# A conditioned transformer block on eight cores: new engine orders in attention, and the second norm taken tile by tile

## What was changed

The order of instructions is changed on all five engines, and with it the order of the ring's uses.

- The value weights are loaded ahead of the late conditioning weights; the attention gates and second modulation are spread ahead of the fc2 weights.
- The last passes of the first q/k product go chunk by chunk, so each chunk is complete before the next; ScalarE takes these chunks ahead of splitting the value weights.
- The modulation of the second half's first two channel blocks is one instruction each for scaling, shift, upper and lower part. They stand in one bank.
- Scores, second-half q/k, values, transposes and weighing are ordered anew on TensorE, and ScalarE and VectorE follow. The weighing signals after each bank of heads.
- The second norm of a tile is transposed into a ring bank of its own (`ln`), and its upper and lower parts are taken by tile. Roots of tiles 2 and 3 are taken one by one. The output transposes of tile 3 move to the ring and stand behind the first two fc1 chunks; the second half's norm transposes stand inside fc1 and fc2 of the first half.

```diff
-RING_ORDER = ([("qk", 0, c) for c in range(3)] + [("ada",), ("v", 0), ("v", 1), ("qk", 1, 0), ("qk", 1, 1), ("ot", 0)]
-              + [("qk", 1, 2), ("pr", 0), ("qk", 1, 3), ("ot", 1), ("pr", 1), ("v", 2), ("v", 3), ("ot", 2), ("pr", 2)]
-              + [("fc1", 0, c) for c in range(2)] + [("pr", 3)]
-              + [("fc1", 0, c) for c in range(2, FC)] + [("fc2", 0), ("fc2", 1)]
+RING_ORDER = ([("qk", 0, c) for c in range(3)] + [("ada",), ("qk", 1, 0), ("qk", 1, 1), ("v", 0), ("qk", 1, 2), ("v", 1), ("qk", 1, 3)]
+              + [("ot", 0), ("pr", 0), ("ot", 1), ("pr", 1), ("v", 2), ("v", 3), ("ot", 2), ("ln", 0), ("ln", 1), ("pr", 2)]
+              + [("fc1", 0, c) for c in range(2)] + [("ot", 3)] + [("fc1", 0, c) for c in range(2, 5)] + [("pr", 3)]
+              + [("fc1", 0, c) for c in range(5, 8)] + [("ln", 2), ("fc1", 0, 8), ("fc2", 0), ("ln", 3), ("fc2", 1)]
...
# SyncE
+            sp.dma_start(v_raw, w_v).then_inc(s_v_ld, 16)
             sp.dma_start(wada_late[0:KADA], w_late).then_inc(s_late, 16)
-            sp.dma_start(v_raw, w_v).then_inc(s_v_ld, 16)
...
# ScalarE, from the end of the first modulation to the second half
+            t1_hi(2)
+            for c in range(HEADS4 // 2):
+                take_qk(0, c)
             hi(s_v_ld, 16, wv[:, A_HI, :], v_raw[:, 0, :])
             hi(s_v_ld, 16, wv[:, B_HI, :], v_raw[:, 1, :])
             hi_rest(s_v_ld, 16, wv[:, R, :], v_raw[:, 2, :])
-            for c in range(HEADS4 // 2):
-                take_qk(0, c)
+            t1_hi_both()
+            t1_hi_second_rest()
...
+            exp(3, 0)
+            take_v(3)
             take_pt(3, 0)
-            fc2_hi(2)
-            take_pt(3, 1)
             take_ot(2)
             t2_hi(0)
+            exp(3, 1)
+            t2_hi(1)
+            take_pt(3, 1)
...
# VectorE, second norm of tiles 0 and 1 and the scores of tile 3
+            add_attention(1)
+            score_max(3, 0)
+            k = variance(1, 1, k)
             k = root(0, 1, 3, k)
...
             ln2(0)
-            softmax(3, 0)
+            less_max(3, 0)
             k = root(1, 1, 4, k)
             outputs(2)
-            softmax(3, 1)
+            score_max(3, 1)
             ln2(1)
-            outputs(3)
+            less_max(3, 1)
             t2_lo(0)
+            t2_lo(1)
...
# TensorE, in the first q/k product: passes 0 to 4 as before, then
+                for c in range(HEADS4 // 2):
+                    for k in range(by_pass, len(PASSES)):
+                        if c == 0:
+                            pe.wait_ge(s_w_lo, k - 3)
...
+                        for kind in range(2):
                             last = q_and_k(places[c], 0, c, kind, k, False, k == len(PASSES) - 1 and kind == 1)
-                        if k == len(PASSES) - 1:
-                            last.then_inc(ready["qk"], 1)
+                    last.then_inc(ready["qk"], 1)
...
# TensorE, the second norm of a tile
             def transpose_second_norm(t):
+                to = claim("ln", t)
                 pe.wait_ge(s_h2, t + 1)
                 for n in range(2):
+                    tr(to[:, cols(n)], h[:, t, cols(n)], ident[:, :])
+                tr(to[0:RW, 2 * P:3 * P], h[:, t, 2 * P:2 * P + RW], ident[:, :]).then_inc(ready["ln"], 1)
...
# TensorE, the order (after)
             transpose_first_norm(1)
             scores(0, 0)
             scores(0, 1)
+            late_conditioning()
+            scores(1, 0)
+            second_q_and_k(0)
+            second_q_and_k(1)
+            transpose_probs(0, 0)
             values(0)
+            second_q_and_k(2)
+            scores(1, 1)
+            transpose_probs(0, 1)
             values(1)
             transpose_probs(1, 0)
+            weigh_values(0, 0)
+            weigh_values(0, 1)
+            second_q_and_k(3)
             transpose_probs(1, 1)
             transpose_outputs(0)
+            scores(2, 0)
+            weigh_values(1, 0)
+            weigh_values(1, 1)
             project(0)
             transpose_outputs(1)
+            scores(2, 1)
+            transpose_probs(2, 0)
             project(1)
+            scores(3, 0)
             values(2)
             transpose_probs(2, 1)
+            values(3)
+            weigh_values(2, 0)
+            weigh_values(2, 1)
             scores(3, 1)
             transpose_probs(3, 0)
+            transpose_outputs(2)
+            transpose_second_norm(0)
+            transpose_second_norm(1)
+            project(2)
             transpose_probs(3, 1)
+            weigh_values(3, 0)
+            weigh_values(3, 1)
             pe.wait_ge(s_w_lo, FC1_LO)
             up(0, 0, 2)
+            transpose_outputs(3)
+            up(0, 2, 5)
             project(3)
+            up(0, 5, 8)
+            transpose_second_norm(2)
+            up(0, 8, FC)
             pe.wait_ge(s_w_lo, ALL_LO)
+            down(0, 0, 8)
             transpose_second_norm(3)
+            down(0, 8, FC)
+            down(1, 0, FC)
             up(1, 0, FC)
```

More of the change, by code:

```diff
@@ L143, in block_program @@
         s_cond_tr, s_mod_mm, s_mod_tr, s_ht1 = (sem(n) for n in ("s_cond_tr", "s_mod_mm", "s_mod_tr", "s_ht1"))
-        ready = {kind: sem(f"s_{kind}_ready") for kind in ("ht2", "qk", "v", "ada", "ot", "pr", "fc1", "fc2")}
+        ready = {kind: sem(f"s_{kind}_ready") for kind in ("ln", "qk", "v", "ada", "ot", "pr", "fc1", "fc2")}
         s_score, s_pt, s_pv = sem("s_score"), sem("s_pt"), sem("s_pv")
@@ L181, in ht1_place, with both_blocks @@
         def ht1_place(g_, n):
-            where = ((score[0], 0), (score[1], 0), (pt_ps[0], 0)) if g_ == 0 else ((pt_ps[0], 0), (pt_ps[1], 0), (pt_ps[1], HT))
+            where = ((score[0], 0), (score[1], 0), (pt_ps[0], 0)) if g_ == 0 else ((pt_ps[0], 0), (pt_ps[0], HT), (pt_ps[1], 0))
             bank_, at = where[n]
             return bank_[0:P if n < 2 else RW, at:at + HT]
+        def both_blocks():
+            return pt_ps[0][:, :].rearrange("p (n t) -> p n t", n=2)
         def cols(t):
@@ L286, in _, with fc2_lo, g_lower @@
             lo(9, wfc1[LOW, R, :], fc1_raw[LOW, 2, :], wfc1[LOW, R, :], 9, 4)
-            for n in range(FC):
+            def fc2_lo(n):
                 lo(10 + n, wfc2[:, 1, n, :], fc2_raw[:, n, :], wfc2[:, 0, n, :], 10 + n // 3)
[L289 to L294, removed]
+            def g_lower(c):
                 pool.wait_ge(s_g_hi, c + 1)
                 pool.tensor_tensor(g_lo[:, c, :], g32[:, c % 2, :], g_hi[:, c, :], ALU.subtract).then_inc(s_g_lo[0], 1)
-                if c == FC // 2:
-                    roots(TH, TH, 5)
+            pool.wait_ge(s_w_lo, FC1_LO)
+            roots(0, 1, 3)
+            fc2_lo(0)
+            roots(1, 1, 4)
+            for n in range(1, FC):
+                fc2_lo(n)
+            g_lower(0)
+            roots(2, 1, 5)
+            for c in range(1, 6):
+                g_lower(c)
+            roots(3, 1, 6)
+            for c in range(6, FC):
+                g_lower(c)
             pool.wait_ge(s_bfc2, 16)
@@ L332, in hi_rest, with t1_hi, t1_hi_both, t1_hi_second_rest @@
                 nc.scalar.activation(to, of, ACT.Identity, scale=keep[:, :]).then_inc(s_w_hi, 1)
-            def t1_hi(g_, n):
-                act.wait_ge(s_mod, g_ * 3 + n + 1)
+            def t1_hi(n):
+                act.wait_ge(s_mod, n + 1)
                 rows = slice(0, P if n < 2 else RW)
-                nc.scalar.activation(tok[rows, (A_HI, B_HI, R)[n], half(g_)], ht1_place(g_, n), ACT.Copy).then_inc(s_t1_hi, 1)
+                nc.scalar.activation(tok[rows, (A_HI, B_HI, R)[n], half(0)], ht1_place(0, n), ACT.Copy).then_inc(s_t1_hi, 1)
+            def t1_hi_both():
+                act.wait_ge(s_mod, 4)
+                nc.scalar.activation(tok[:, A_HI:B_LO:2, half(1)], both_blocks(), ACT.Copy).then_inc(s_t1_hi, 1)
+            def t1_hi_second_rest():
+                act.wait_ge(s_mod, 5)
+                nc.scalar.activation(tok[0:RW, R, half(1)], ht1_place(1, 2), ACT.Copy).then_inc(s_t1_hi, 1)
             def take_qk(g_, c):
@@ L359, in take_pt @@
                 act.wait_ge(s_pt, p * 2 + b + 1)
-                if p > 0 and b == 0:
-                    act.wait_ge(s_pv, p)
+                if p > 0:
+                    act.wait_ge(s_pv, (p - 1) * 2 + b + 1)
                 nc.scalar.activation(probs_t[:, 4 * b:4 * b + 4, :].rearrange("p a b -> p (a b)"), pt_ps[b][:, :],
@@ L374, in take_ot, with t2_hi @@
                 last.then_inc(s_ot, 1)
-            def t2_hi(g_):
-                act.wait_ge(ready["ht2"], g_ * 2 + 1)
-                nc.scalar.activation(tok[:, A_HI:B_LO:2, half(g_)], score[0][:, :].rearrange("p (n t) -> p n t", n=2),
+            def t2_hi(t):
+                act.wait_ge(ready["ln"], t + 1)
+                of = bank("ln", t)
+                nc.scalar.activation(tok[:, A_HI:B_LO:2, cols(t)], of[:, 0:2 * P].rearrange("p (n t) -> p n t", n=2),
                                      ACT.Copy).then_inc(s_t2_hi, 1)
```

(162 more changed lines are left out.)

107 lines of the change are left out of this document (33 added, 74 removed).

## The computation

```
# x (64, 64, 288), c (64, 1, 288), 16 heads of 18, FF = 1152, all float32
ada = silu(c) @ W_ada + b_ada
shift_msa, scale_msa, gate_msa, shift_mlp, scale_mlp, gate_mlp = split(ada, 6)
h = layernorm(x) * (1 + scale_msa) + shift_msa
q, k, v = heads of (h @ W_qkv + b_qkv)
attn = softmax((q * 18**-0.5) @ k^T)                 # 64 x 64 per sequence and head
x = x + gate_msa * ((attn @ v) @ W_proj + b_proj)
h = layernorm(x) * (1 + scale_mlp) + shift_mlp
x = x + gate_mlp * (gelu_tanh(h @ W_fc1 + b_fc1) @ W_fc2 + b_fc2)
```

## The kernel as it stood

| | before |
|---|---|
| time, three runs | 119.18, 119.86, 120.0 us; median 119.86 us |
| time of the profiled execution | 119.86 us |
| its span on the slowest core (core 4) | 118.1 us; the eight cores 114.6 to 118.1 us |
| busy: TensorE, VectorE, ScalarE, GpSimd | 98.9, 58.0, 54.0, 43.8 us |
| chain that ended last | TensorE 54%, DMA 13%, VectorE 11%, ScalarE 10%, issue 4% |

### Its profile

The page is one execution under the profiler, slowest core; times in us unless marked ns, Lnnn a source line. Parts: engine busy times, 40 slices in busy tenths (PEclk is TensorE's granted clock), DMA queues, the critical chain, the costliest instruction groups (busy, mean ns, idle before and its releaser), DMA issues.

```text
span 118.1 us, 2379 instructions; the slowest of 8 cores (114.6 to 118.1 us)
## 1 busy us (share of the span) xinstructions
PE 98.9 (84%) x939; PEld 85.9 (73%) x939; DVE 58.0 (49%) x154; ACT 54.0 (46%) x113; POOL 43.8 (37%) x62
## 2 busy tenths in 40 slices
PE   5949699593699999998929957998999959999980
PEld 1335599292589899986928945876899859999980
DVE  5868680455544110154796073207446994554312
ACT  3773701934874035635227209506497020797000
POOL 7524840806409100727830000710478998000000
PEclk9999999999855558999995555559999999999997
DMA  4999999816889993000000000000000001100011
GB/s 106 241 255 308 225 205 373 356 37 155 245 208 209 217 208 65 0 0 6 0 3 6 0 0 0 0 0 0 6 0 0 0 0 56 50 0 0 0 50 50
DMA packets 5118, 10.74 MB, mean 91 GB/s; under 512 B 522, under 2 KB 2738, under 8 KB 5012
## 3 DMA queue, kind: packets, MB, share of 16 engines
q1 hardware_dynamic: 5088, 10.58, 34.2%
q10 hardware_dynamic: 20, 0.02, 0.1%
HBM read 9.97 MB, written 0.63 MB: 90 GB/s over the span
## 4 chain that ended last, share of the span: by engine, by line
PE 54%; DMA 13%; DVE 11%; ACT 10%; issue 4%; SPq 3%; POOL 1%; DVEq 0%; ACTq 0%
DMA raw<-in_w_v 13%; PE ring L756 9%; PE ring L903 9%; PE ring L762 8%; PE score L840 6%; PE pv L861 5%; PE ring L881 4%; PE pt L849 4%; PE ring L810 3%; ACT wfc L326 2%; PE ring L883 2%; DVE probs L533 2%; DVE row_max L526 2%; PE ring L821 1%; DVE h L575 1%
## 5 line engine op out<-in xcount | busy, mean ns | idle before, releaser
L762 PE MATMUL ring<-tok,wqk 128*128 128x256 f32 x98 | 16.9, 327 | 1.2 <-issue 1.2
L762 PEld LDWEIGHTS ring<-tok,wqk 128*128 128x128 f32 x98 | 15.2, 229 | 1.9 <-issue 1.6
L756 PE MATMUL ring<-tok,wfc 128*128 128x256 f32 x126 | 16.2, 285 | 0.5 <-DVE tok L582 0.3
L756 PEld LDWEIGHTS ring<-tok,wfc 128*128 128x128 f32 x126 | 15.5, 188 | 1.1 <-issue 0.5
L271 POOL TENSOR_TENSOR wfc<-fc_raw,wfc 128x288 fp32r<-128x288 f32 (+1 forms) x12 | 9.2, 800 | 18.3 <-ACT wfc L326 9.2
L903 PE MATMUL ring<-wfc,g_hi 128*128 128x288 f32 x72 | 14.6, 297 | 0.0
L271 POOL TENSOR_TENSOR wfc<-raw,wfc 128x288 fp32r<-128x288 f32 x9 | 7.2, 798 | 17.5 <-ACT wfc L326 16.6
L849 PE MATMUL pt<-ident,probs 128*128 128x128 f32 x32 | 7.4, 372 | 7.0 <-ACT probs L356 7.0
L840 PEld LDWEIGHTS score<-qkt 18*64 18x64 f32 x256 | 9.9, 161 | 2.4 <-issue 1.4
L903 PEld LDWEIGHTS ring<-wfc,g_hi 128*128 128x128 f32 x72 | 11.5, 189 | 0.0
L840 PE MATMUL score<-qkt 18*64 18x64 f32 x256 | 11.0, 251 | 0.2 <-ACT qkt L342 0.2
(11 more groups left out here) (125 smaller groups left out, 171.2 us busy)
## 6 DMA issues: line engine op xcount, KB each, us to landing
fc_raw<-in_w_fc SPq DMA_DIRECT2D x3, 576.0 KB, 17.3
ada_space<-in_w_late SPq DMA_DIRECT2D x1, 1296.0 KB, 15.4
raw<-in_w_fc SPq DMA_DIRECT2D x3, 432.0 KB, 7.1
ada_space<-ada_scratch SPq DMA_DIRECT2D x4, 288.0 KB, 10.8
ada_space<-ada_scratch SPq DMA_DIRECT2D x2, 576.0 KB, 11.9
raw<-in_w_qk SPq DMA_DIRECT2D x3, 288.0 KB, 9.0
ada_space<-in_w_early SPq DMA_DIRECT2D x1, 648.0 KB, 6.6
x_sb<-in_x SPq DMA_DIRECT2D x2, 288.0 KB, 5.6
```

The costliest lines, as they stand in the source:

```text
L756: return mm(to[0:count, 0:HT], w[:, of_w, channels], tok[:, of_tok, half(g_)], start=k == 0, stop=k == len(PASSES) - 1)
L762: return mm(to[:, kind * HT:(kind + 1) * HT], wqk[:, of_w, at:at + P], tok[:, of_tok, half(g_)], start=start, stop=stop)
```

## Expected

TensorE was taken to bound the kernel, by its order as much as its work. Savings of 1.2, 3.5 and 1.3 us sum to 6.0 us; less 1.6 us for new waits, net 4.4 us, so 115.5 us, range 111.0 to 119.5 us.

## Measured

Faster: a run takes 11.9% less time than it did.

| | before | after |
|---|---|---|
| time, 13 runs each | 120.04 us (119.05 to 121.47) | 107.33 us (104.98 to 111.0) |
| ratio after / before | | 0.8814, 95% interval 0.8753 to 0.8875 |
| profiled execution | 119.86 us, span 118.1 us | 106.53 us, span 104.7 us |
| its spans by core | 114.6 to 118.1 us | 99.5 to 104.7 us |
| its granted TensorE clock by core | 0.863 to 0.896 | 0.912 to 0.959 |

The kernel is 12.7 us faster at the medians and 14.2 us by the ratio; 115.5 us was predicted.

The account below looks back on a forecast made before the run.

Parts of the forecast that it names:

- two long stretches at 1.2 GHz: TensorE busy at clock 0.50 at 36 to 42 us, 0.52 at 62 to 68 us; expected to move, nothing counted.
- 6.0 us gross and 4.4 us net: Sum of the three savings around TensorE's waits, and what is left after 1.6 us for new waits.
- The wait for the q/k copy: TensorE waits for a copy that stood on ScalarE behind the value weights; all 1.2 us were to go.
- the 7.0 us of waits for exponentials: TensorE idles three times around the softmaxes; other work fills the gaps, a wait stays in the last tiles; 3.5 us saved.
- The last norm's 1.7 us: TensorE's wait for the last tile's second norm; tile 3 normed by itself, transposes further apart; 1.3 us saved.
- longer in-order queues: New waits from more handovers by tile and four norms instead of two; 1.6 us set against the savings.
- the norm of tile 1: Ahead of tile 3's subtraction on VectorE, it empties TensorE before the first up product: 122 us; slower by over 1%, 0.10.

## Looking back

### Why the prediction was wrong

The direction was right and the size was not: 115.5 us was forecast with 111.0 us as the lower end, and the kernel takes 107.3 us.

**The step that failed is the clock.** The prediction named TensorE's two long stretches at 1.2 GHz and then said that they would move rather than go, and counted nothing for them. The first one went, and the second shrank from 17 us to 7 us on five of eight cores. Before, TensorE idled 1.2 us near 22 us and 2.9 us near 28 us and then worked for 7 to 14 us, by core, at half clock; after, it is busy from 20 to 36 us without a break at a clock of 1.00. What such stretches cost was measured by filling the waits of the kernel before with useless matmuls: filling the front alone took 4.7 us off (120.05 to 115.37), and filling the front and the late part took 8.5 us off (111.55), with no order changed and none of the waits' causes taken away. In reverse, a 2.2 us gap put back into the new front was followed by the half clock on seven cores (the eighth had fallen just ahead of it, behind a wait of 0.7 us), and 4.4 us were lost by the second projection instead of 2.2. The whole kernel lost less, 1.2 us at the medians (107.33 to 108.5), as a later wait and its low stretch went. The Trainium skill says in "TensorE: Matmul & The Clock Gate", section "What's actually happening", that the full clock is held by activity and that low is the default; the rows here agree, as with the front filled no core was below 1.00 from 20 to 50 us. The same page, in "HAM oscillation — how this bites in real kernels", tells of a matmul kernel whose bursts alternate with waits for DMA and start slow after each; here the wait was for exponentials.

**The terms for waiting were too small as well.** With the clock full in both kernels the orders are worth about 8.5 us (107.7 less 98.9 us on cores at full clock, less a few tenths that the filling costs). On the slowest core they are worth 6.4 us: before with its waits filled takes 0.9347 of the time of before, after with its late waits filled 0.8811. 6.0 us gross and 4.4 us net were forecast. The wait for the q/k copy (1.2 us counted) is gone; the first scores come 3.6 us earlier, of which 1.7 us is the late conditioning that moved behind them, so 1.9 us stand against 1.2. Half of the 7.0 us of waits for exponentials was counted (3.5 us), and 5.8 us of these went. The last norm's 1.7 us went (1.3 counted): from the first up product to that of the second half it is 18.5 us instead of 19.4, with 0.6 us more work in it. The 1.6 us set against all this for longer in-order queues were about right, with 1.4 us for the norm of tile 1 and 0.3 to 0.7 us for the outputs. A wait of 0.5 to 1.6 us ahead of the first projection comes on top; nothing in the prediction stood for it. The rest of the 8.5 us was hidden before: at half clock TensorE came late enough not to wait for ScalarE's copies of the last transposed probabilities, and at full clock it waits 1.1 and 0.5 us for them.

**Where it happened** was not foreseen either. The prediction's terms give the early and the late part like weight. With the new front and the late part as before, the kernel took 107.87 us, so the front carries 12 us of 12.7. The tile-by-tile norm, the ring banks for it and the new order of tiles 2 and 3 shorten the median core by 2.4 us (102.9 to 100.5); on the slowest core they cannot be told from nothing (107.87 to 106.6 us at the medians). Part of the front's gain shows up late: the stretch from the second projection to the first up product shrank from 24.4 to 20.9 us with its orders untouched, as a wait for exponentials went from 2.2 to 0.7 us and the low stretch from 17 us to between 7 and 14.

**The main cause**, then: in the first two tiles the q/k chunks are taken at once, and late conditioning, scores and second-half q/k, which need no softmax, stand between the first scores and the transposes of their probabilities. TensorE neither waits 4.1 us there (1.2 and 2.9) nor runs the next 7 to 14 us at half clock, and the late part starts sooner and loses less to the clock in its turn: 12 of 12.7 us with this front alone. About half of the whole gain is the clock: of the 14.2 us by the ratio, 7.8 us come from filling the waits of before with no order changed, and 6.4 us from the orders.

What stays open. Which piece of the front matters most (q/k by chunk, value weights first, fused modulation, order on TensorE) was not tried apart, nor was the new late part with the old front. Nor does the new front keep the full clock on every core. It loads the late conditioning weights behind the value weights, and in the profiles of the kernels with this front TensorE waited 0.6 to 1.2 us for them near 22 us on six cores in all; on three of these the clock fell right behind it, for 7 to 10 us. Whether another place for this load would help was not tried. The wait ahead of the first projection has no releaser in the profile (core 2 of the kernel after):

```profile
40.34 0.19 PEld L938 LDWEIGHTS ring<-wproj,ot 126*128 126x128 f32 x1
...
42.01 2.08 PE L938 MATMUL ring<-wproj,ot 126*128 126x288 f32 x4 [1.60 <-issue]
```

The weights are loaded at 40.3 us and the matmul starts at 42.0. The DMA engines are full then (share 1.13, 390 GB/s at 41 to 42 us), and with the fc2 weights loaded ahead of the spread the wait was at most 0.95 us. The Trainium skill says in "Runtime: NRT & Kernel Launch", section "Instruction fetch mechanics", that a sequencer fetches its instructions over a DMA queue of its own; that such a fetch was late here is a guess that no run shows.

The times of after spread more than those of before (104.98 to 111.0 against 119.05 to 121.47) with core spans of 98.7 to 109.2 us about a median of 101.5. Each core falls into further low stretches or not, its span follows its clock (99.5 us at 0.958, 104.7 us at 0.912), and the slowest of eight counts.

### What to carry to other kernels

Before pricing a wait of TensorE, read the granted clock of the 10 us behind it: here filling waits of 1.2 and 2.9 us took 4.7 us off without doing anything useful. Filling the waits with useless matmuls into free banks is a cheap way to measure that second cost, and it pays by itself where no useful work can be put there (8.5 us here). Expect no gain elsewhere from it: filling the front left the late low stretch as it was. A faster TensorE also uncovers waits that its low clock hid, so take the waits again at full clock. When a load is moved, look at what stands behind the instructions that wait for it on in-order engines: with the fc2 weights issued behind the spread and the old late part, one such mismatch cost 5.7 us (113.56 against 107.87).

### What the runs showed of the hardware that was not expected

- With a single idle time of 2.2 us put into dense work, the clock fell to 1.2 GHz on seven cores within some 2 us of its end, for 3 to 7 us. Shorter waits did it on some cores and not on others: it fell behind 0.7 us on the eighth core (for 10 us) and behind 0.9 us at 22 us on core 5 of after with its late waits filled, while on core 0 of that same execution it stayed at 1.00 behind 1.2 us. Idle times of 0.6 us at 13 us and of 0.5 us at 41 us left it at 1.00 in the profile of after.
- Bf16 matmuls of ones, 128 x 512, held the clock in the waits: 23 of 40 core spans at 0.995 or more with 38 of them added to the kernel, where none of before is above 0.924.
- Cores with the same program in one execution differ by 5.2 us (99.5 to 104.7 us), nearly all of it the clock: the slower one ran at 0.50 for 17 us and the faster one for 7 us, and 10 us at half speed are about 5 us. In before they differed by 3.5 us.
